# Expert rows scattered by token from GpSimd, layer-1 scores as three fp32r products, sparsemax clipping on ScalarE for seven of eight chunks

## The chip, the cores and the metric

The program runs on one core of one Trainium2 chip. The metric is the device time of one execution in microseconds. Engines are named as in the profile: PE (TensorE matmul), PEld (its weight loads), DVE (VectorE), ACT (ScalarE), POOL (GpSimd), SP (SyncE, which here only issues DMAs).

## What is computed

Two transformer layers over x of shape (2, 2048, 256), so 4096 tokens of 256 numbers. Cut to what matters:

```
xn = layernorm(x)
x  = x + attention(xn)            # 16 heads of 16, 4 kv heads, causal, through latents
       + moe(xn)                  # 8 experts, top 2, room for 1280 rows each; a row that finds no room gives 0
xn = layernorm(x)
x  = x + pattern_attention(xn)    # per head: scores against 32 fixed keys, then sparsemax(z) = max(z - tau, 0)
       + moe_ffn(xn)              # 8 experts of 128 plus a shared one of 256, all computed densely
```

In `moe` each token's two results are weighted by its gates and added. In `sparsemax`, tau comes from the sorted scores of the head: tau = max over k of (sum of the k largest - 1)/k.

## The kernel before

The program is one sequence of blocks; a block ends when all engines have come to its end. `latents` makes q, k, v. `attention` works on 16 head pairs; between its tiles ACT, PE and POOL prepare the weights of layer 1 (among them `to_scores`, the matrix that turns a normalised token into its 16 x 32 scores), DVE computes the routing, and POOL writes each token's row to its two slots in `buf` (`dispatch`, L743; 64 indirect DMAs of 128 rows). POOL also masks the causal tiles there (L754).

`experts` (blocks of 256 rows, 5 per expert, 40 in all, counted m) has per block: PE transposes (L1465), `hidden` (L1474, four pieces f = 0 to 3), `output` of the block before (L1484, between pieces 1 and 2). ACT applies the gelu (L1523) and rounds h to fp32r (`high`, L1527), POOL computes the rest (`hT` low part, L1516), and PE's `output(m)` waits for all four low parts. ACT copies the result out of PSUM (`keep`, L1532) and issues one DMA of 256 consecutive rows to `expert_out` (`store`, L1536). Nothing else is on POOL.

`mixing` (16 steps of 256 tokens, counted t) forms x1 = x + attention projection + gates times the two expert rows, its layernorm and the router's logits. POOL gathers the expert rows, 64 indirect DMAs (L1714), up to three steps ahead. PE: transposes of the attention output (`turn`, L1727), `project` (L1738), `route` (L1748), `logits` (L1757). ACT: copy of the transposes (L1779), square root (L1784), normalisation (L1788), columns (L1794). DVE: `total` (L1812 adds x; L1817 and L1824 add the gated rows), statistics, `choose`. SP loads x (L1695) and stores x1 (L1701).

`layer1` works on 8 chunks c of 512 tokens; each chunk has 10 expert pieces i (two shared, eight routed). Per piece PE does `up` (L2079, L2084, L2089), `down` of the piece before (L2105), and in pieces 1 to 4 also `turn(c-1, i-1)` ahead of `up` (L2053: four transposes of the clipped scores z) and `mix(c-1, i-1)` behind it (L2064); in pieces 6 to 9 it does the scores of the next chunk (L2042: two fp32 matmuls). ACT in a piece: `turned` (L2146, a Relu out of PSUM), `silu` (L2170), `mixed` (L2151). DVE sorts the chunk's scores (L2223, L2225; 28 steps of 1.2 us), finds tau (L2236 to L2250), and subtracts tau from all of z in one instruction (L2253); besides, it multiplies (`hidden`, L2261) and adds the bias to new scores (`keep_scores`, L2204). All three engines execute in program order, so a waiting instruction holds back what stands behind it. `turn` waits for `over_ready`, which L2253 raises. The order of DVE's sort steps over the pieces comes from a table of costs (`ITEMS`). `finish` projects the result and adds it.

Of the kernel before, what the change touches and what calls it, by code (L numbers as in the profile page):

```python
# [40 lines left out]
SLOTS = NX * CAP  # L41
NPAT = 32
# [59 lines left out]
def latents(nc, d, s):  # L102

    with ExitStack() as ctx:  # L104
# [31 lines left out]
        turned_in += [s["first_rows"][:, u].rearrange("p t e -> p (t e)") for u in range(2)]  # L136
# [336 lines left out]
def attention(nc, d, s):  # L473

    with ExitStack() as ctx:
# [16 lines left out]
        k2 = s["first_rows"][:].rearrange("p i t e -> p (i t e)").bitcast(BF16)  # L492
# [14 lines left out]
        xrow = [[sb(f"xrow{i}{k}", [P, E]) for k in range(2)] for i in range(2)]  # L507
# [13 lines left out]
        zeros = scratch(E)  # L521
# [12 lines left out]
        loc, within, drop, slot, slot_low, slot_put, kept = (scratch(KT) for _ in range(7))  # L534
        FAR = float(1 << 20)
# [40 lines left out]
        pats_in = sem("pats_in")  # L576
        small_in = sem("small_in")
# [82 lines left out]
        def _(sp):  # L660
# [39 lines left out]
            sp.dma_start(below, d["c_below"]).then_inc(routing_in, 16)  # L700
            for n in range(HPAIRS):
                last = n == HPAIRS - 1
                max_store(n, 1, PER_A * HPAIRS + 2 if last else PER_A * (n + 1) + M1_SLOT + 2)
                if n + 2 < HPAIRS:
                    load(n + 2)
                if not last:
                    max_store(n + 1, 0, PER_A * (n + 1) + M0_SLOT + 2)
            assert HPAIRS % 3 == 1
# [11 lines left out]
        def _(pool):  # L720

            pool.memset(zeros, 0.0).then_inc(ones_ready, 1)
# [9 lines left out]
            def fetch(n):  # L732
                for w in range(2):
# [3 lines left out]
                    pool.dma_start(xrow[n % 2][w][:], d["xn"][t * P:(t + 1) * P]).then_inc(xrow_in[n % 2], 16)  # L737

            def dispatch(n):
                pool.wait_ge(xrow_in[n % 2], 32 * (n // 2 + 1))  # L740
                for w in range(2):
                    for c in (2 * n + w, TILES + 2 * n + w):
# [67 lines left out]
            blanks = d["buf"].rearrange("(a p r) e -> a p r e", p=P, r=8)  # L810
            for n in range(HPAIRS):
                for p in range(NPC):
                    if n == 0 and p % 4 == 0:
                        pool.dma_start(blanks[p // 4], zeros.unsqueeze(1).to_broadcast([P, 8, E])).then_inc(buf_blank, 16)
# [20 lines left out]
            for i in range(2):  # L835
                pool.wait_ge(put[i], 16 * 2 * TOPK * (HPAIRS // 2))

        @block.scalar
        def _(act):
# [63 lines left out]
            for k in range(EC):  # L903
                act.wait_ge(pe_step, at_pe[f"fold{k}"])
                st.did(act.copy(columns(s["to_scores"][:, k], E), pQ))
# [237 lines left out]
        def _(dve):  # L1143
# [9 lines left out]
            def choose(p):  # L1153
# [17 lines left out]
                elif p == 35:  # L1171
                    dve.wait_ge(routing_in, 32)
# [7 lines left out]
            def place(p):  # L1180
# [30 lines left out]
                elif p == 27:  # L1211
                    dve.wait_ge(route_step, 86)
                    dve.tensor_scalar(slot_low, slot, float(SLOTS - 1), None, ALU.min).then_inc(route_step, 1)
                    dve.tensor_tensor(slot_put, slot, drop, ALU.add).then_inc(route_step, 1)
                elif p == 28:
                    dve.wait_ge(route_step, 88)
                    dve.tensor_copy(s["slot_get"][:], slot_low).then_inc(route_step, 1)
                    dve.tensor_copy(s["slot_put"][:], slot_put).then_inc(route_step, 1)
# [121 lines left out]
def experts(nc, d, s):  # L1340
# [5 lines left out]
    with ExitStack() as ctx:  # L1346
# [16 lines left out]

        w_in = [[sb(f"w_in{i}{a}", [P, EC, 2 * F], F32R) for a in range(2)] for i in range(2)]
# [6 lines left out]
        y = [sb(f"y{i}", [P, RT, E]) for i in range(2)]  # L1371
# [16 lines left out]
        y_made = sem("y_made")  # L1388
        y_ready = sem("y_ready")
        y_stored = [sem(f"y_stored{i}") for i in range(2)]  # L1390
# [4 lines left out]
        rows_out = d["expert_out"].rearrange("(m t p) e -> m p t e", t=RT, p=P)  # L1395
# [19 lines left out]

        CUTS = len(pieces(0))
# [18 lines left out]
        def _(sp):  # L1435
# [5 lines left out]
            def rows(m, i):  # L1441
                wait(sp, xT_made, m - 1)
                sp.dma_start(x[i], one(rows_in, m)).then_inc(x_loaded[i], 16)
# [10 lines left out]
            with sp.Fori(0, ROUNDS - 1) as j:  # L1454
                round_(j, True)
            round_(ROUNDS - 1, False)
# [1148 lines left out]
```

## Time and profile before

| | us |
|---|---|
| median of 3 runs | 2149.48 (2141.78 to 2159.85) |
| profiled execution | 2140.49, its span 2138.8 |
| latents, attention | 0 to 1062 |
| experts | 1062 to 1442 |
| mixing | 1442 to 1565 |
| layer1 | 1565 to 2096 |
| finish | 2096 to 2139 |

Over the span PE is busy 92%, DVE 72%, ACT 48%, POOL 24%, at a mean granted TensorE clock of 0.966 of 2.4 GHz. A timeline row gives start, length, engine, line, operation, output<-input, count, and in brackets the idle time before and what ended it. "remote" and "issue" are ends of a wait that the profile puts down to no instruction of another engine.

### The profile page before, as it was taken

To read this page: it belongs to the slowest core of one execution; us is meant where nothing else is said; L and a number is where in the kernel's file an instruction comes from. 1 tells how busy PE (TensorE), PEld (TensorE's weight loads), DVE (VectorE), ACT (ScalarE), POOL (GpSimd) and SP (SyncE) were. 2 spreads that over 40 slices of the span, in tenths; PEclk is the share of its full clock that TensorE was granted. 3 is DMA by queue.
4 is the path that set the end of the run, shared out by engine and by line. 5 is a ranking of instruction groups with operands and counts; after the bars stand their busy time and mean duration, and the time that the engine had idled before them with its cause. 6 is when DMAs were issued, how large, how long until landed. Compare 5 with 4: busy or idle time off the path is not lost. (4 is left out here: it accounts for less than half of the span.)

```text
span 2138.8 us, 35073 instructions
## 1 busy us (share of the span) xinstructions
PE 1965.6 (92%) x11874; PEld 1193.9 (56%) x11874; DVE 1531.8 (72%) x3473; ACT 1036.2 (48%) x2246; POOL 515.9 (24%) x932
## 2 busy tenths in 40 slices
PE   7869999999999999999799999986678999999998
PEld 3433333333333333333299999985556777777776
DVE  6888988888888888888054333325578898988883
ACT  3436667677776767777744444433331122221112
POOL 4654123322222222222233333336400000000000
PEclk9989999999999999999999999997889999999998
DMA  5555111111110111110133222215410000000005
GB/s 194 182 176 203 58 39 57 56 40 41 40 35 33 39 42 43 44 43 11 54 99 101 89 84 88 90 40 175 135 50 20 1 20 20 21 20 20 10 11 162
DMA packets 111780, 143.69 MB, mean 67 GB/s; under 512 B 12152, under 2 KB 96768, under 8 KB 111232
## 3 DMA queue, kind: packets, MB, share of 16 engines
q1 hardware_dynamic: 87248, 98.09, 14.4%
q0 software_dynamic: 10400, 31.47, 4.3%
q10 hardware_dynamic: 13968, 12.06, 1.7%
q8 instruction: 88, 1.44, 0.3%
q14 instruction: 76, 0.62, 0.1%
HBM read 85.10 MB, written 56.10 MB: 66 GB/s over the span
## 5 line engine op out<-in xcount | busy, mean ns | idle before, releaser
L854 ACT ACTIVATE at_wt<-at_B 128x512 f32<-128x512 f32 (+3 forms) x1280 | 607.3, 537 | 255.6 <-PE at_B L953 238.0
L1259 DVE TENSOR_REDUCE at_piece_max<-at_A 128x1 f32<-128x512 f32 x768 | 488.1, 682 | 71.5 <-PE at_A L934 67.7
L971 PE MATMUL at_O<-at_wt,at_v 128*32 128x512 f32 (+3 forms) x2560 | 313.2, 542 | 0.0
L754 POOL TENSOR_SCALAR_AFFINE_SELECT at_wt<-at_wt 128x128 f32<-128x128 f32 x512 | 148.1, 294 | 630.3 <-ACT at_wt L854 621.7
L1256 DVE CUSTOM_DVE_ANT_0 at_junk<-at_A,s_hide 128x128 bf16<-128x128 f32 (+3 forms) x512 | 230.3, 487 | 63.6 <-PE at_A L934 62.7
L1474 PE MATMUL ex_H<-ex_xT,ex_w_in 128*128 128x256 f32 x1920 | 248.3, 286 | 4.0 <-DVE ex_xT L1581 4.0
L1474 PEld LDWEIGHTS ex_H<-ex_xT,ex_w_in 128*128 128x128 f32 x1920 | 237.5, 193 | 4.4 <-DVE ex_w_out L1586 4.4
L1595 DVE TENSOR_TENSOR ex_h<-ex_act_a,ex_H 128x256 f32<-128x256 f32 x160 | 66.8, 418 | 213.1 <-ACT ex_act_a L1523 213.0
L2170 ACT ACTIVATE l_act_g<-l_G 128x512 f32<-128x512 f32 x80 | 48.0, 600 | 305.7 <-PE l_G L2084 241.3
L934 PE MATMUL at_A<-s_k,s_q 96*128 96x512 bf16 (+2 forms) x480 | 165.3, 362 | 25.5 <-PEq L104 9.6
L1516 POOL TENSOR_TENSOR ex_hT<-ex_h,ex_hT 128x256 fp32r<-128x256 f32 x160 | 123.8, 778 | 254.2 <-ACT ex_hT L1527 254.2
L953 PE MATMUL at_B<-s_q,s_k 99*128 99x512 bf16 x480 | 160.2, 352 | 5.8 <-ACT at_wt L854 5.0
L2105 PE MATMUL l_D<-s_down,l_h 128*128 128x256 f32 x640 | 153.9, 383 | 2.8 <-DVE l_h L2261 2.8
L934 PE MATMUL at_A<-s_raw_out,s_raw_in 96*128 96x512 bf16 (+3 forms) x400 | 138.6, 355 | 7.1 <-DVE at_piece_max L1259 2.3
L934 PE MATMUL at_A<-s_first_rows,at_q 96*128 96x512 bf16 (+3 forms) x400 | 137.2, 351 | 7.4 <-DVE at_piece_max L1259 1.8
L2105 PEld LDWEIGHTS l_D<-s_down,l_h 128*128 128x128 f32 x640 | 120.1, 191 | 34.3 <-issue 13.2
L953 PE MATMUL at_B<-s_raw_in,s_raw_out 99*128 99x512 bf16 (+3 forms) x400 | 136.6, 348 | 2.1 <-ACT at_wt L854 1.9
L953 PE MATMUL at_B<-at_q,s_first_rows 99*128 99x512 bf16 (+3 forms) x400 | 136.4, 348 | 1.6 <-ACT at_wt L854 1.2
L2079 PE MATMUL l_G<-l_xp,s_gate_up 128*128 128x512 f32 x480 | 137.1, 420 | 0.0
L2089 PE MATMUL l_U<-l_xp,s_gate_up 128*128 128x512 f32 x480 | 130.1, 406 | 0.0
L2225 DVE TENSOR_TENSOR l_order<-l_order 128x1024 f32<-128x1024 f32 x104 | 127.1, 1222 | 1.9
L934 PEld LDWEIGHTS at_A<-s_k,s_q 96*128 96x128 bf16 x480 | 47.0, 98 | 143.0 <-DVE at_piece_max L1259 69.2
(275 smaller groups left out, 2881.2 us busy)
## 6 DMA issues: line engine op xcount, KB each, us to landing
buf<-at_room POOLq DMA_DIRECT2D x10, 1024.0 KB, 9.0
s_first_rows<-buf SPq DMA_DIRECT2D x40, 256.0 KB, 2.7
expert_out<-ex_y ACTq DMA_DIRECT2D x40, 256.0 KB, 2.2
s_raw_in<-in_W_in SPq DMA_DIRECT2D x8, 1024.0 KB
q_parts<-parts SPq DMA_DIRECT2D x16, 384.0 KB, 3.4
s_down<-in_x SPq DMA_DIRECT2D x8, 512.0 KB, 4.7
xn<-s_raw_in SPq DMA_DIRECT2D x8, 512.0 KB, 5.4
at_v<-v SPq DMA_DIRECT2D x16, 256.0 KB, 3.0
```

Source lines behind the costliest of these rows:

```text
L754: pool.affine_select(block_, block_, [[1, P]], ALU.is_ge, 0.0, base=0, channel_multiplier=-1).then_inc(hidden, 1)
L854: act.activation(wt[(HP * p + h) % NE_][:, q0:CH], pB_of(p, h, u)[:, q0:CH], ACT.Exp, scale=D ** -0.5).then_inc(wt_ready, 1)
L934: pe.matmul(pA[slot % NA][:, 0:w], q[n % 3][0:STACK, h, i * P:(i + 1) * P], k[n % 3][0:STACK, k0:k0 + w], start=True, stop=True).then_inc( ...
L953: pe.matmul(pB_of(p, h, u)[:, q0:CH], k[n % 3][:, kt * P:(kt + 1) * P], q[n % 3][:, h, j * CH + q0:(j + 1) * CH], start=True, stop=True).t ...
L971: pe.matmul(pO[j % 2][rows, q0:CH], vs[n % 3][:, kt // TPC, kt % TPC, :], wt[(HP * p + h) % NE_][:, q0:CH], start=kt < 2 and not late, sto ...
L1256: ins = dve.tensor_tensor_reduce(junk[(HP * i + h) % 4][:, 0:w], pA[slot % NA][:, 0:w], hide[:, CH - w:CH], 1.0, NEG, ALU.add, ALU.max, ac ...
L1259: ins = dve.tensor_reduce(top, pA[slot % NA][:, 0:w], AX.X, ALU.max)
L1474: ins = pe.matmul(pH[f][:, a, :], w_in[w][wq][:, k, cols], xT[i][xq][:, k, :], start=(n == 0), stop=(n == len(terms) - 1))
L2079: ins = pe.matmul(pG[i % 2][:], s[f"gate_up{b}"][:, e, k, :], xp[c % 2][:, a, k, :], start=(a, b, k) == steps[0], stop=(e >= NX and (a, b, ...
L2089: ins = pe.matmul(pU[i % 2][:], s[f"gate_up{b}"][:, e, EC + k, :], xp[c % 2][:, a, k, :], start=(a, b, k) == steps[0], stop=(a, b, k) == s ...
L2105: ins = pe.matmul(pD[t // 2][:, t % 2, :], h[i % 2][:, t * P:(t + 1) * P], s["down"][:, ORDER[i], :], start=False, stop=(i == MLPS - 1 and ...
L2225: dve.tensor_tensor(dv[:, :, 0:half], low, high_m, ALU.max).then_inc(sort_step, 1)
```

## The change

1. **Token numbers travel with the rows.** `buf` gets two columns more: in front the token number of the first choice or a far value, behind it the expert of the second choice. POOL writes both into the row before dispatch (two tiny copies per pair of blocks). In `experts` DVE computes from them, in two instructions on 128x2 (`find_target`), the row of `expert_out` (now one row per token and choice) where each result belongs. ACT's `store` goes; instead POOL issues two indirect DMAs per block, between its low parts 0 and 1 (`STORE_AT` is 1), after a wait for the copied result. `mixing` then reads plain rows by SP, and its 64 gathers on POOL go. Rows without a result are cleared in attention by eight 1 MB DMAs. The loops of SP, POOL and DVE in `experts` are written out.
2. **Scores from parts.** `to_scores` and the tokens' columns are each split into a rounded and a rest part in fp32r, and the scores are six fp32r matmuls instead of two fp32 ones. The rest of the columns costs DVE two instructions on 128x512 per chunk; ACT makes the columns in two instructions instead of eight, in piece 4. `to_scores` is split once, in `mixing` step 4 (ACT) and 5 (DVE).
3. **Clipping on ScalarE.** Tau is now kept negative. For all chunks but the last, DVE's subtraction goes; ACT does max(z - tau, 0) in place, one instruction per head and tile (128x32, tau as bias), 16 in a row for tile t of the chunk before, behind `mixed` of piece t (pieces 0 to 3). `turn(c, t)` waits for tile t's clips.
4. `mixed` of the second half lies in other memory; small semaphores are merged.

```diff
@@ experts, POOL (ACT's store is removed)
+            for m in range(PAIR * ROUNDS):
+                for f in range(FC):
+                    if f == STORE_AT and m:
+                        for t in range(RT):
+                            store(m - 1, t)
+                    pool.wait_ge(h_high, FC * m + f + 1)
+                    pool.tensor_tensor(hT[m % 2][1][:, f, :], h[m % 2][:, f, :],
@@ mixing, SP (the block of POOL is removed)
+            def load_rows(t):
+                wait(sp, sums, SUMS * (t - NR + 1))
+                for k in range(TOPK):
+                    sp.dma_start(ye[k][t % NR][:], ye_rows[k][t]).then_inc(rows_in[t % NR], 16)
@@ layer1, PE
-                for k in range(EC):
-                    ins = pe.matmul(pZ[:], xT_score[:, k, t, :], s["to_scores"][:, k, :],
+                for a, b, k in steps:
+                    ins = pe.matmul(pZ[:], xT_score[a][:, k, t, :], s[f"to_scores{b}"][:, k, :],
...
-                    pe.wait_ge(over_ready, c + 1)
+                pe.wait_ge(over_ready, TPC * c + t + 1)
@@ layer1, ACT
+            def over(c, t):
+                act.wait_ge(sort_step, SORT_STEPS * (c + 1))
+                for hd in range(H):
+                    cols = z[c % 2][:, t, hd * NPAT:(hd + 1) * NPAT]
+                    ins = act.activation(cols, cols, ACT.Relu, bias=tau[:, t * H + hd:t * H + hd + 1])
+                ins.then_inc(over_ready, 1)
...
                     if mixes:
                         mixed(c - 1, i - MIX)
-                    if c + 1 < NCH and i < EC:
-                        columns(c + 1, i)
+                    if c and i < TPC:
+                        over(c - 1, i)
+                    if c + 1 < NCH and i == COLS_AT:
+                        for k in range(EC):
+                            columns(c + 1, k)
@@ layer1, DVE
+            def score_lows(c, k):
+                dve.wait_ge(score_cols, EC * c + k + 1)
+                dve.tensor_tensor(score_view(1, k), score_rows(c, k), score_view(0, k).bitcast(F32),
+                                  ALU.subtract).then_inc(score_low, 1)
```

ACT's queue in `layer1` before, pieces 1 to 3 of a chunk (l_wT is the output of `turned`, l_act_g of `silu`, s_mixed of `mixed`):

```order
L2146 ACTIVATE l_wT<-l_Z 128x512 [waits l1_wT_made]
L2170 ACTIVATE l_act_g<-l_G 128x512 [waits l1_h_ready,l1_gate_made]
L2151 COPY s_mixed<-l_O 128x256 [waits l1_ao_made]
L2158 COPY l_xT_score<-s_attn 128x128 [waits l1_z_made]
L2158 COPY l_xT_score<-s_attn 128x128 x3
L2146 ACTIVATE l_wT<-l_Z 128x512 [waits l1_wT_made]
L2170 ACTIVATE l_act_g<-l_G 128x512 [waits l1_h_ready,l1_gate_made]
L2151 COPY s_mixed<-l_O 128x256 [waits l1_ao_made]
```

The same place in the changed kernel (L2206 is `turned`, L2238 `silu`, L2222 `mixed`, L2213 a clip):

```order
L2213 ACTIVATE l_z<-l_z,l_tau 128x32 [waits l1_sort_step]
L2213 ACTIVATE l_z<-l_z,l_tau 128x32 x15
L2206 ACTIVATE l_wT<-l_Z 128x512 [waits l1_wT_made]
L2238 ACTIVATE l_act_g<-l_G 128x512 [waits l1_h_ready,l1_gate_made]
L2222 COPY s_mixed_first<-l_O 128x256 [waits l1_ao_made]
L2213 ACTIVATE l_z<-l_z,l_tau 128x32 [waits l1_sort_step]
L2213 ACTIVATE l_z<-l_z,l_tau 128x32 x15
```

Sixteen clips now stand between `mixed` of one piece and `turned` of the next.

PE's queue at the same place in the changed kernel (L2124 is `mix`, L2165 `down`, L2113 `turn`, L2139 the gate half of `up`):

```order
L2124 MATMUL l_O<-s_values,l_wT 128x64 [waits l1_ao_ready,l1_wT_ready]
L2124 MATMUL l_O<-s_values,l_wT 128x64 x3
L2165 MATMUL l_D<-s_down,l_h 128x256 [waits l1_h_ready]
L2165 MATMUL l_D<-s_down,l_h 128x256 x3
L2113 MATMUL l_Z<-s_ident,l_z 128x128 [waits l1_wT_ready,l1_over_ready]
L2113 MATMUL l_Z<-s_ident,l_z 128x128 x3
L2139 MATMUL l_G<-l_xp,s_gate_up 128x512 [waits l1_act_ready]
```

Before, only the first `turn` of a chunk waited for `over_ready`; now each of the four does, and only `down` stands between `mix` and `turn`.

POOL's queue in `experts` in the changed kernel, a little more than two blocks (L1544 is `store`, L1555 the low parts):

```order
L1555 TENSOR_TENSOR ex_hT<-ex_h,ex_hT 128x256 [waits ex_h_high] x4
L1544 DMA expert_out<-ex_y,ex_target 8192x256 [waits ex_y_ready,ex_target_ready]
L1544 DMA expert_out<-ex_y,ex_target 8192x256
L1555 TENSOR_TENSOR ex_hT<-ex_h,ex_hT 128x256 [waits ex_h_high] x4
L1544 DMA expert_out<-ex_y,ex_target 8192x256 [waits ex_y_ready,ex_target_ready]
```

Before, the low parts stood there alone; now each fourth one is preceded by a wait for the result of the block before and two indirect issues.

## Rows read from the trace of the kernel before

**Rows 1.** Busy time by stretch: length, PE, PEld, DVE, ACT, POOL, clock, DMA, GB/s
```profile
1442.00:1565.00 123.00, 77.90 (x400) 65.19 (x400) 69.59 (x337) 39.05 (x82) 61.48 (x64) 0.78 0.47 139
1580.00:2075.00 495.00, 474.36 (x2313) 365.38 (x2311) 446.87 (x427) 100.86 (x203) 0.00 (x0) 0.99 0.04 14
```
**Rows 2.** Waits in mixing: total, times, longest
```profile
ACT mx_aT L1779 <- remote: 36.0, 7, 9.2
```
**Rows 3.** Timeline of DVE in mixing, first and last two steps
```profile
1452.73 0.69 DVE L1812 TENSOR_TENSOR mx_part<-mx_W,mx_x 128x512 f32<-128x512 f32 x1 [17.96 <-issue]
...
1548.95 0.68 DVE L1812 TENSOR_TENSOR mx_part<-mx_W,mx_x 128x512 f32<-128x512 f32 x1
1553.51 0.68 DVE L1812 TENSOR_TENSOR mx_part<-mx_W,mx_x 128x512 f32<-128x512 f32 x1
```
**Rows 4.** Timelines of PE, ACT and POOL in mixing around one such wait
```profile
1526.61 0.60 PE L1727 MATMUL mx_A<-s_ident,s_attn 128*128 128x128 f32 x4
...
1534.30 0.95 POOL L1714 DMA_INDIRECT mx_ye<-expert_out,s_slot_get  x1 [0.30 <-issue]
...
1537.34 0.59 ACT L1779 COPY mx_aT<-mx_A 128x512 f32<-128x512 f32 x1 [9.22 <-remote]
```
**Rows 5.** Timeline of layer1, pieces 0, 1, 3 and 4 of a chunk
```profile
1709.23 0.60 ACT L2170 ACTIVATE l_act_g<-l_G 128x512 f32<-128x512 f32 x1 [7.06 <-PE l_G L2079]
1712.15 0.60 PE L2053 MATMUL l_Z<-s_ident,l_z 128*128 128x128 f32 x4
...
1724.54 0.60 PE L2053 MATMUL l_Z<-s_ident,l_z 128*128 128x128 f32 x4
...
1729.12 0.37 ACT L2151 COPY s_mixed<-l_O 128x256 f32<-128x256 f32 x1 [1.70 <-PE l_O L2064]
...
1730.70 0.60 PE L2053 MATMUL l_Z<-s_ident,l_z 128*128 128x128 f32 x4
```
**Rows 6.** Timeline of ACT: four in-place instructions with a per-partition scale
```profile
1586.17 1.71 ACT L2186 ACTIVATE s_down<-s_down,l_mean 128x256 f32<-128x256 f32 x4 [4.59 <-DVE l_mean L2327]
```
**Rows 7.** Groups of instructions by form: line, engine, shapes, count, busy us, mean ns
```profile
L2186 ACT ACTIVATE s_down<-s_down,l_mean 128x256 f32<-128x256 f32 x4 | 1.7, 498 | 4.6 <-DVE l_mean L2327 4.6
L1784 ACT ACTIVATE mx_std<-mx_var_eps 128x2 f32<-128x2 f32 x16 | 3.3, 209 | 8.1 <-DVE mx_var_eps L1842 6.7 <-DVE mx_mean_var L1838 1.3
L2253 DVE TENSOR_TENSOR l_z<-l_z,l_tau 128x2048 f32<-128x2048 f32 x7 | 16.0, 2283 | 0.0
```
**Rows 8.** Busy time by stretch, around pauses of PE; columns as in rows 1
```profile
1433.91:1436.15 2.24, 0.00 (x0) 0.00 (x0) 0.42 (x1) 1.08 (x3) 1.49 (x3) 1.00 0.13 44
1436.15:1439.30 3.15, 3.14 (x24) 2.94 (x24) 0.00 (x0) 0.00 (x0) 0.00 (x0) 1.00 0.00 0
2073.58:2075.61 2.03, 0.00 (x1) 0.00 (x1) 2.03 (x3) 0.00 (x0) 0.00 (x0) 1.00 0.00 0
2077.60:2080.00 2.40, 1.71 (x8) 1.10 (x6) 1.44 (x3) 0.60 (x1) 0.00 (x0) 0.50 0.00 0
1625.34:1629.20 3.86, 3.86 (x5) 1.78 (x6) 0.58 (x2) 0.00 (x0) 0.00 (x0) 0.50 0.02 4
```
**Rows 9.** Timelines of layer1: scores, then `up`, at full clock
```profile
1613.33 1.88 PE L2042 MATMUL l_Z<-s_to_scores,l_xT_score 128*128 128x512 f32 x4
...
1616.58 1.75 PE L2079 MATMUL l_G<-l_xp,s_gate_up 128*128 128x512 f32 x6
```
**Rows 10.** Timelines of ACT, POOL and PE in experts, one block
```profile
1204.94 0.59 ACT L1532 COPY ex_y<-ex_Y 128x512 f32<-128x512 f32 x1 [2.31 <-PE ex_Y L1484]
1208.64 0.86 POOL L1516 TENSOR_TENSOR ex_hT<-ex_h,ex_hT 128x256 fp32r<-128x256 f32 x1 [0.88 <-ACT ex_hT L1527]
1210.81 3.04 PE L1484 MATMUL ex_Y<-ex_w_out,ex_hT 128*128 128x256 f32 x24
```
**Rows 11.** Timeline of POOL in attention: two indirect issues of `dispatch`
```profile
322.39 0.99 POOL L743 DMA_INDIRECT buf<-at_xrow,s_slot_put  x1 [0.44 <-issue]
323.68 0.97 POOL L743 DMA_INDIRECT buf<-at_xrow,s_slot_put  x1 [0.30 <-issue]
```

More of the change, by code:

```diff
@@ L41 @@
 SLOTS = NX * CAP
+FAR = float(1 << 20)
 NPAT = 32
@@ L506, in attention @@
         raw = [sb(f"raw{i}", [P, CH]) for i in range(2)]
-        xrow = [[sb(f"xrow{i}{k}", [P, E]) for k in range(2)] for i in range(2)]
+        xrow = [[sb(f"xrow{i}{k}", [P, E + 2]) for k in range(2)] for i in range(2)]
         KT = TOPK * TILES
@@ L533, in attention @@
         tile_count, tile_before = (scratch(KT * NX) for _ in range(2))
-        loc, within, drop, slot, slot_low, slot_put, kept = (scratch(KT) for _ in range(7))
-        FAR = float(1 << 20)
+        loc, within, drop, slot, slot_put, kept = (scratch(KT) for _ in range(6))
+        scores_raw = sb("scores_raw", [P, EC, H * NPAT])
         def half(i):
@@ L904, in _ @@
                 act.wait_ge(pe_step, at_pe[f"fold{k}"])
-                st.did(act.copy(columns(s["to_scores"][:, k], E), pQ))
+                st.did(act.copy(columns(scores_raw[:, k], E), pQ))
                 mlp_copy(4 + k)
@@ L1362, in experts @@
         raw_in, raw_out = s["raw_in"], s["raw_out"]
+        y = [sb(f"y{i}", [P, RT, E]) for i in range(2)]
         w_in = [[sb(f"w_in{i}{a}", [P, EC, 2 * F], F32R) for a in range(2)] for i in range(2)]
@@ L1388, in experts @@
         y_made = sem("y_made")
+        target_ready = sem("target_ready")
         y_ready = sem("y_ready")
-        y_stored = [sem(f"y_stored{i}") for i in range(2)]
+        y_stored = s["y_stored"]
         sums_inverse = sem("sums_inverse")
@@ L1452, in round_ @@
                         weights(2 * j + i // PER + 1)
-            with sp.Fori(0, ROUNDS - 1) as j:
-                round_(j, True)
-            round_(ROUNDS - 1, False)
+            for j in range(ROUNDS):
+                round_(j, j + 1 < ROUNDS)
         @block.tensor
@@ L1558, in round_ @@
                             keep(m - 1, 1 - b)
-                        if f == 2 and not (first and i == 0):
-                            store(m - 1, 1 - b)
                         if f == 2:
@@ L1572, in _ @@
             keep(PAIR * ROUNDS - 1, 1)
-            store(PAIR * ROUNDS - 1, 1)
-            for i in range(2):
-                act.wait_ge(y_stored[i], 16 * (PAIR // 2 * ROUNDS))
         @block.vector
@@ L1597, in round_ @@
                             xT_rest(m + 1, 1 - b)
+                        if f == 1 and not (last and i == PAIR - 1):
+                            find_target(m + 1, (m + 1) % 8)
                         if f == 2:
@@ L1619, in _ @@
             xT_rest(0, 0)
-            round_(0, True, False)
-            with dve.Fori(1, ROUNDS - 1) as j:
-                round_(j, False, False)
-            round_(ROUNDS - 1, False, True)
+            find_target(0, 0)
+            for j in range(ROUNDS):
+                round_(j, j == 0, j == ROUNDS - 1)
 def mixing(nc, d, s):
@@ L2175, in _ @@
             for k in range(TOPK):
-                act.activation(score[:, k], s["top"][:, :, k], ACT.Sigmoid).then_inc(scored, 1)
+                act.activation(score[:, k], s["top"][:, :, k], ACT.Sigmoid).then_inc(act_scaled, 1)
             for c in range(NCH):
@@ L2332, in _ @@
             dve.memset(ones[:], 1.0).then_inc(ones_ready, 1)
+            for k in range(EC):
+                score_lows(0, k)
             pick()
@@ L2489, in _ @@
                 add(t, t)
-            with dve.Fori(1, ROUNDS - 1) as j:
+            for j in range(1, ROUNDS - 1):
                 for u in range(2):
@@ L2523, in build @@
         keep("route", [P, EC, NX])
-        keep("to_scores", [P, EC, H * NPAT])
         keep("score_bias", [P, H * NPAT])
@@ L2544, in build @@
             experts(nc, d, s)
+        for a in range(2):
+            keep(f"to_scores{a}", [P, EC, H * NPAT], F32R)
         keep("top", [P, TILES, 8])
@@ L2547, in build @@
         mixing(nc, d, s)
-        keep("mixed", [P, TILES, E])
+        keep("mixed_first", [P, TILES // B, E])
+        s["mixed"] = (s["mixed_first"], normal_rows(s)[:, 0:TILES // B])
         layer1(nc, d, s)
```

201 lines of the change are left out of this document (125 added, 76 removed).

## The prediction

> **What bounds the kernel now.** I first read the busy times by stretch. In layer1 PE works 474.36 of 495.00 us at a granted clock of 0.99, DVE 446.87 and ACT only 100.86 [rows 1]: PE sets the time, and whatever makes PE wait is added to it. Mixing is different: in its 123.00 us no engine is busy for more than 77.90 (PE, at a clock of 0.78) and DVE has 69.59 [rows 1], so waits set its time. The waits of the stretch then say which: ACT's copy of the transposes (L1779) stood 36.0 us in 7 waits, the longest 9.2, for something that the profile calls "remote" [rows 2]. The timeline around the longest shows PE done with the transposes at 1526.61 + 0.60 = 1527.21, while ACT copies them only at 1537.34. In between POOL issues gathers, the last from 1534.30 to 1535.25, and ACT starts 2.1 us behind its end [rows 4]. I take it that ACT is held back while POOL issues a burst of gathers. The row does not prove it, and a rival below prices the opposite.
>
> **Mixing: the gathers go.** DVE's `total` starts its 16 steps from 1452.73 to 1553.51 [rows 3]: 100.8 us for 15 steps, 6.72 each. The last step, after the last gather, took 1553.51 - 1548.95 = 4.56 [rows 3], and DVE's own work is 69.59/16 = 4.35 a step [rows 1], so 4.56 is near what DVE allows. Fifteen steps of 4.56 are 68.4, which takes off 32.4. The split of `to_scores` puts back about one copy of 0.59 (nearest row [rows 4]) and one subtraction of 0.68 (nearest row [rows 3]). That leaves some -31, and I take **-30**. The bytes stay: 139 GB/s over 123 us [rows 1] is 1.07 MB a step, so a step of 4.56 asks for 234 GB/s, at a DMA share of 0.47 x 123/(16 x 4.56) = 0.79. That is not full, but close enough to keep me from expecting more. Bounds: 0 if the waits were not the gathers', and -34 if the start gains as well.
>
> **Experts: the stores move to POOL.** No row here shows an indirect DMA in a burst of two beside these low parts. The nearest are `dispatch`'s issues: 0.44 idle + 0.99, then 0.30 + 0.97, so 2.70 us for both [rows 11]. ACT has copied the result at 1204.94 + 0.59 = 1205.53. Behind it the two issues reach 1208.23, and the three low parts that stand after them, at 0.86 or less, reach 1210.81 at the latest. PE starts the next `output`, which waits for them, at 1210.81 [rows 10]. The margin is thus nil to small in such a block. I take **+3** over the 40 blocks. The bounds are 0 (the low parts take less than 0.86) and +39 (1 us in every block, about one more issue). The 8 clearing transfers and two extra tiny copies in attention lie beside PE's work there. I price them at **+1** (0 to 3).
>
> **Layer1: the clips.** This is the largest term. The trace has no 128x32 instruction with a pointer for bias. Nearest is L2186, in place with a pointer for scale: four of 128x256 end after 1.71 us and each is 498 ns long [rows 6, 7], so one starts (1.71 - 0.498)/3 = 0.404 after another. Copies of 512 and 256 columns last 0.59 and 0.37 [rows 4, 5]: 0.86 ns a column, so 224 columns fewer take off 0.193. That gives 0.21 from start to start and 0.305 for the last, so 16 clips need 15 x 0.21 + 0.305 = **3.46 us**. Lower bound: L1784 takes 209 ns for 2 columns [rows 7]; less the overlap of 0.094 (0.498 - 0.404) and with 0.026 for 30 columns more it is 0.14 a clip, or 2.4 us for 16. Upper bound: no overlap, 0.305 a clip, 4.9 us.
>
> Where do they lie? In piece 3 `turn` starts at 1724.54 and the `mixed` behind it at 1729.12, ending at 1729.49, which is 4.95 after `turn`. The next `turn` is at 1730.70, 6.16 after the last [rows 5]. Now `turn` must have the 16 clips of its tile, which ACT begins after `mixed` (I use +4.84, since the next instruction starts before a copy has wholly ended). They end at +8.30, and with the wait's 0.05 PE starts at +8.35 instead of +6.16: **2.19 us of PE wait**, in pieces 2, 3 and 4. In piece 0 no `mixed` stands ahead: `silu` starts at 1709.23, the clips after 0.5 and end at 1713.19, against `turn` at 1712.15 [rows 5], so 1.08. Queued behind the waiting `turn` is all of PE's next piece, and behind the clips ACT's `turned` and `silu`. So nothing catches up: 3 x 2.19 + 1.08 = 7.65 a chunk, and over seven chunks **+54**. The bounds of a clip make it 3 x 1.1 = 3.3 a chunk, **+22** (clips of 2.4 us), or 13.4 a chunk, **+94** (clips of 4.9 us).
>
> What DVE loses in return, 7 subtractions of 2.28, 16.0 us in all [rows 7], is worth nothing while PE waits for ACT. The cover of that zero is the wait itself: with cheap clips it would be worth little too, since DVE has 446.87 of 495. The 14 new instructions for the rests of the columns are 14 x 0.68 = 9.5 us on DVE (size from [rows 3]), less than it saves. Only the first chunk, with nothing ahead, shows them: **+1**.
>
> The Trainium skill bears on this term. "ScalarE: Activation LUTs", section "Rules for kernel authors", wants relu, max and add on VectorE and not on ScalarE. The trace agrees on the work: DVE does all of it in 16.0 us, ACT would need 448 x 0.21 = 94. By that rule part 3 is a loss whatever else the change brings.
>
> **Layer1: the scores.** Two fp32 score matmuls (four passes of 512) last 1.88 us, six fp32r matmuls of 512 last 1.75 [rows 9]: -0.13 for each of about 30 tiles, **-4**.
>
> **Layer1: the clock.** Each of the 21 waits of 2.19 leaves PE idle that long. The profile has both answers to such a pause. After one of 2.03 us that ends at 2075.61 the granted clock is 0.50 in 2077.60 to 2080.00; after one of 2.24 that ends at 1436.15 it is 1.00 [rows 8]. Half clock, the level of 1.2 GHz, stands for 3.86 us of full work at another place [rows 8] and costs half of that, 1.9. I take it for 7 in 10 of the waits: 21 x 0.7 x 1.9 = **+28**, between 0 and +40.
>
> **Sum.** +1 +3 -30 +54 +1 -4 +28 = +53. The profiled execution took 2140.49, so 2193.5. The median of the runs, 2149.48, is 9 above it; I add half of that: **2198 us**.
>
> **The rivals.**
> - *Forecast*: waits of about 2.2 us in front of `turn`, most of them with half clock behind. Chance 0.50, own range 2180 to 2215.
> - *The clock stays up*: the pauses are there, but 1.00 is granted behind them, as after 1436.15 [rows 8]. 2198 - 28 = 2170. Against it speaks the pause of 2.03 and that 21 alike are unlikely all to be spared. Chance 0.18.
> - *Faster*: the clips overlap so well that `turn` does not wait. Its place is the gap of 6.16 - 4.84 = 1.3 us between `mixed` and the next `turn`. At 16 clips in 1.3 us (0.07 each) nothing is lost, and the sum is +1 +3 -30 +1 -4 = -29: 2111.5, with the same half of 9 2116. The point at which it decides is the wait per chunk that eats 29 us, 29/7 = 4.1 or 1.4 a piece: clips of 2.7 us, 0.16 each. The lower bound of 0.14 [rows 7] would still give 2138. For it speaks that bound, against it the pointer row [rows 6]. Chance 0.12.
> - *The change does not speed mixing*: ACT's waits are not the gathers'; something else of that stretch, such as the transfers themselves, holds it. Then 2198 + 30 = 2228. For it: the profile says "remote" and names no engine; against it: the wait's end 2.1 us behind the burst's [rows 4]. Chance 0.12.
> - *POOL becomes the bound of experts*: an indirect issue there takes longer than `dispatch`'s, and each `output` waits 1 us more: 2198 - 3 + 39 = 2234. For it speaks the nil margin [rows 10, 11], against it that POOL was idle before each low part. Chance 0.08.
>
> **How the numbers follow.** About 1%, 21 us, is what a measurement of this kernel can tell from no change. Slower by more than that are the forecast, the unsped mixing and the bound experts, 0.70; a little of the forecast's lower tail, 0.02, falls within 1%: 0.68. Within 1% is the case of the steady clock (2170, just inside) with that tail: 0.20. Faster: 0.12. The range runs from 2155 (steady clock and clips somewhat shorter) to 2240 (unsped mixing or bound experts). It leaves out the faster case and the far ends of clips without overlap, which is under 2 in 10.
>
> **What would show it.** Right: in layer1 of the changed kernel PE's first transposes of z wait for ACT's L2213, about 28 times, some 54 us in all; a clip is near 0.3 long and starts 0.21 after the one before; the clock of 1580 to 2075's counterpart falls below 0.97; mixing takes 93 us in place of 123, and ACT has no "remote" wait above 2 us there; the stretch of experts grows by less than 5. Wrong in part: "remote" waits remain in mixing though POOL issues nothing; PE waits in experts for POOL's low part; `turn` waits, yet the clock stays at 0.99. Wrong altogether: no wait for L2213, because the clips take less than 1.3 us. Most of all the forecast hangs on 0.21: each 0.01 of it is 0.15 us for each of 28 tiles, 4 us.

## The result: 2209.5 us, and the profile after

| | before | after |
|---|---|---|
| median of 10 runs, us | 2148.8 (2141.8 to 2159.9) | 2209.5 (2203.7 to 2213.7) |
| span of the profiled execution | 2138.8 | 2211.2 |
| experts, from the first to the last copy of a result | 353.0 | 370.0 |
| from there to the first `total` of mixing | 13.4 | 19.0 |
| first to last `total` of mixing | 100.8 | 70.9 |
| layer1, first to last instruction | 527.3 | 607.8 |
| finish | 43.3 | 42.3 |

The changed kernel is slower: its time is 1.028 times that of before, 95% interval 1.026 to 1.030. The medians lie 60.7 us apart and the two profiled spans 72.4, because the profiled execution of before was faster (2140.5 us) than all ten of its runs. The first and the last copy of a result in experts give the first line of the table. In the timeline of ACT they stand, for the kernel before, as

```profile
1086.33 0.59 ACT L1532 COPY ex_y<-ex_Y 128x512 f32<-128x512 f32 x1 [1.36 <-PE ex_Y L1484]
...
1439.33 0.59 ACT L1532 COPY ex_y<-ex_Y 128x512 f32<-128x512 f32 x1 [4.11 <-PE ex_Y L1484]
```

and for the changed kernel, with DVE's first and last `total` (L1859) of mixing, as

```profile
1086.57 0.59 ACT L1573 COPY ex_y<-ex_Y 128x512 f32<-128x512 f32 x1 [1.36 <-PE ex_Y L1512]
...
1456.59 0.59 ACT L1573 COPY ex_y<-ex_Y 128x512 f32<-128x512 f32 x1 [6.36 <-PE ex_Y L1512]
...
1475.55 0.69 DVE L1859 TENSOR_TENSOR mx_part<-mx_W,mx_x 128x512 f32<-128x512 f32 x1 [25.75 <-PE mx_W L1782]
...
1546.45 0.68 DVE L1859 TENSOR_TENSOR mx_part<-mx_W,mx_x 128x512 f32<-128x512 f32 x1
```

The busy times by stretch, for mixing and for layer1 of the changed kernel (length, PE, PEld, DVE, ACT, POOL, clock, DMA share, GB/s), answer to [rows 1]:

```profile
1459.00:1558.00 99.00, 68.84 (x400) 58.36 (x400) 70.16 (x338) 40.32 (x83) 0.98 (x2) 0.85 0.57 179
1558.00:2166.00 608.00, 518.76 (x2452) 409.43 (x2452) 457.81 (x450) 201.88 (x624) 0.00 (x0) 0.93 0.05 16
```

Mixing is shorter and no wait of ACT is put down to "remote" in it any more. In layer1 ACT's work has nearly doubled (111 us before, 202 now), the clock is 0.93 instead of 0.97, and PE, busy 519 of 608 us, has waits that it did not have. The waits of layer1 say which (total, times, longest):

```profile
PE l_Z L2113 <- ACT l_z L2213: 42.0, 22, 2.1
PE l_Z L2102 <- DVE l_xT_score L2343: 24.7, 8, 6.3
PE l_Z L2102 <- DVE l_z L2275: 9.0, 10, 1.0
PE l_Z L2113 <- issue: 8.6, 7, 2.6
```

L2113 is `turn`, L2213 a clip, L2102 a score matmul. The last row belongs to the clips as well, but for its longest wait of 2.6, which stands behind the last chunk: the others, 0.99 each, stand where the first tile of a chunk is turned. The clips themselves are one group (count, busy us, mean ns, idle time ahead):

```profile
L2213 ACT ACTIVATE l_z<-l_z,l_tau 128x32 f32<-128x32 f32 x448 | 98.0, 310 | 0.0
```

And this is one piece in the timeline, the answer to [rows 5]:

```profile
1735.64 0.37 ACT L2222 COPY s_mixed_first<-l_O 128x256 f32<-128x256 f32 x1 [1.70 <-PE l_O L2124]
1735.91 3.50 ACT L2213 ACTIVATE l_z<-l_z,l_tau 128x32 f32<-128x32 f32 x16
...
1739.46 1.11 PE L2113 MATMUL l_Z<-s_ident,l_z 128*128 128x128 f32 x4 [2.08 <-ACT l_z L2213]
1740.23 2.85 PE L2139 MATMUL l_G<-l_xp,s_gate_up 128*128 128x512 f32 x6
```

Sixteen clips last 3.50 us, and `turn` starts 0.05 behind them, 2.08 us late. The matmuls behind it run at half clock, the level of 1.2 GHz: six of `up` that lasted 1.65 to 1.75 at full clock last 2.85 here.

### The profile page after: what moved, and what is told of

Its sections match the earlier page's. It is cut to its first block and busy times, and to the rows that moved or that the text cites. A ratio compares the mean times of both kernels' runs of the same rounds, so it can differ in the third digit from the quotient of the medians.

```text
span 2211.2 us, 35482 instructions
## 1 busy us (share of the span) xinstructions
PE 1983.6 (90%) x11938; PEld 1216.9 (55%) x11938; DVE 1563.9 (71%) x3561; ACT 1127.3 (51%) x2647; POOL 548.3 (25%) x990
## 5 line engine op out<-in xcount | busy, mean ns | idle before, releaser
L2238 ACT ACTIVATE l_act_g<-l_G 128x512 f32<-128x512 f32 x80 | 47.9, 599 | 307.5 <-PE l_G L2144 246.2
L2165 PE MATMUL l_D<-s_down,l_h 128*128 128x256 f32 x640 | 156.2, 388 | 1.5 <-DVE l_h L2331 1.4
L2139 PE MATMUL l_G<-l_xp,s_gate_up 128*128 128x512 f32 x480 | 145.8, 441 | 0.0
L2331 DVE TENSOR_TENSOR l_h<-l_act_g,l_U 128x512 f32<-128x512 f32 x80 | 54.7, 683 | 126.7 <-PE l_U L2149 66.7
L2149 PE MATMUL l_U<-l_xp,s_gate_up 128*128 128x512 f32 x480 | 137.7, 424 | 0.0
L1512 PE MATMUL ex_Y<-ex_w_out,ex_hT 128*128 128x256 f32 x960 | 126.4, 288 | 11.0 <-POOL ex_hT L1555 10.3
L2165 PEld LDWEIGHTS l_D<-s_down,l_h 128*128 128x128 f32 x640 | 122.8, 195 | 22.2 <-DVE l_h L2331 2.8
L1555 POOL TENSOR_TENSOR ex_hT<-ex_h,ex_hT 128x256 fp32r<-128x256 f32 x160 | 118.5, 770 | 54.4 <-ACT ex_hT L1568 53.5
## 6 DMA issues: line engine op xcount, KB each, us to landing
buf<-at_room POOLq DMA_DIRECT2D x10, 1032.0 KB, 13.4
```

Of the source, the lines that this page charges most:

```text
L1512: ins = pe.matmul(pY[i][:, t, :], hT[i][hq][:, f, t * P:(t + 1) * P], w_out[w][wq][:, f, :], start=(n == 0), stop=(n == len(terms) - 1))
L2139: ins = pe.matmul(pG[i % 2][:], s[f"gate_up{b}"][:, e, k, :], xp[c % 2][:, a, k, :], start=(a, b, k) == steps[0], stop=(e >= NX and (a, b, ...
L2149: ins = pe.matmul(pU[i % 2][:], s[f"gate_up{b}"][:, e, EC + k, :], xp[c % 2][:, a, k, :], start=(a, b, k) == steps[0], stop=(a, b, k) == s ...
L2165: ins = pe.matmul(pD[t // 2][:, t % 2, :], h[i % 2][:, t * P:(t + 1) * P], s["down"][:, ORDER[i], :], start=False, stop=(i == MLPS - 1 and ...
```

## The experiments

The layer1 spans below are from the first to the last instruction of layer1 in the profile of each run. Each ratio is to runs of the kernel before on the same chip and the same occasion. These runs had medians of 2155.7 us (beside the clips back on DVE, the clips alone, half of the clips, part 1 alone), 2157.7 us (clips in another place, both rests in piece 4, late stores, small groups of gathers) and 2148.9 us (the last three experiments). Between occasions the ratios are therefore the safer comparison, and differences of a few microseconds mean nothing.

### The clips back on DVE

```diff
-                                                     (SORTS + 4, 2.3), (SORTS + 5, 2.3)]
+                                                     (SORTS + 4, 2.3), (SORTS + 5, 2.3), (SORTS + 6, 2.3)]
...
-                    if c and i < TPC:
-                        over(c - 1, i)
...
-                if c == NCH - 1:
-                    threshold(c, LAST - SORTS)
```

> The changed kernel with part 3 undone alone: DVE subtracts tau for all chunks again (2.28 us each), ACT has no clips. Theory W (each turn waits for ACT's clips, 6.85 us a chunk, and the pauses let the clock fall 12 times at about 1.6 us): layer1 loses 7 x 6.85 + 12 x 1.6 = 67 us, time about 2143 us, no wait at turn. Rival S (the loss of layer1 comes from the new scores and their parts; the waits at turn only show where other slack went): 2195 us or more.

Measured: 2143.2 us, ratio 0.995 (0.994 to 0.997). Layer1 lasts 534.7 us instead of 607.8, PE has no wait at `turn`, and the clock of layer1 is back at 0.97. Theory W had said 2143. Part 3 thus costs layer1 73 us: PE stands idle for 46 us less here, and is busy for 27 us less (491.6 instead of 518.8). Parts 1 and 2 together are slightly faster than before.

### The clips alone

The kernel before with ACT's `over` in the same place (behind `mixed`, ahead of the columns), `turn` waiting for each tile and tau negative.

```diff
-                    pe.wait_ge(over_ready, c + 1)
...
+                pe.wait_ge(over_ready, TPC * c + t + 1)
...
+                    if c and i < TPC:
+                        over(c - 1, i)
                     if c + 1 < NCH and i < EC:
                         columns(c + 1, i)
```

> The kernel before with part 3 alone: 448 clips on ACT, placed as in the changed kernel. Theory W: the same waits of 6.85 us a chunk and about 19 us of low clock, and up to 2.6 us a chunk more because two column copies of 1.3 us stand behind the clips in pieces 0 and 1: 2149 + 48 + 19 = 2216, up to 2234 us. Rival S: 2149 to 2165 us.

Measured: 2218.8 us, ratio 1.030 (1.028 to 1.032). Layer1 lasts 588.1 us (527.3 before), and PE's waits for clips are the same as in the changed kernel, 42.0 us in 22 times. So 61 of the 73 us come from the clips and their place alone. The other 12 appear only together with parts 1 and 2, and no run takes them apart.

### Half of the clips

```diff
-                for hd in range(H):
+                for hd in range(H // 2):
```

> The changed kernel with clips for the first 8 of 16 heads only, so part of the computation is left out: half of ACT's work there, 1.75 us less a tile. Theory W (what counts is what reaches beyond the room of 1.3 to 1.8 us ahead of turn): the waits of 2.08, 2.07, 1.70 and 0.99 fall to 0.33, 0.32, 0 and 0, the clock stays up behind them: 6.2 x 7 + 19 = 62 less, about 2147 us. Rival L (the cost goes with the number of clips): half of 67 less, 2176 us.

Measured: 2152.8 us, ratio 0.999 (0.997 to 1.001). Layer1 lasts 544.1 us. Half of the clips take away 64 us of layer1 (57 us between the two medians, 63 by the ratios), not 33. PE's waits for clips fall from 42.0 to this:

```profile
PE l_Z L2113 <- ACT l_z L2213: 5.3, 14, 0.4
```

The cost is no price per clip. It is what stands out beyond the room ahead of `turn`, and rival L falls. (This kernel leaves out half of the clipping, so its results are not those of the reference.)

### The clips in another place

The same 448 clips: in piece 0 ahead of `silu`, in pieces 1 to 3 between `silu` and `mixed`.

```diff
+                    if c and i == 0:
+                        over(c - 1, 0)
                     silu(c, i)
+                    if c and 0 < i < TPC:
+                        over(c - 1, i)
...
-                    if c and i < TPC:
-                        over(c - 1, i)
```

> The changed kernel with the clips of a tile moved ahead on ACT: in piece 0 ahead of silu, in pieces 1 to 3 between silu and mixed instead of behind mixed. The same 448 clips. Theory W: silu ends 2.9 us behind turn's start and 16 clips of 0.21 end 3.5 us later, at 6.4 to 6.5 against a turn at 6.2: waits of 0.3 or less in place of 1.70, 2.08 and 2.07, none for the first tile, and the clock stays up behind them. That is 7 x 5.9 + 19 = 60 less than the changed kernel, about 2150 us. A rival by which ACT's clips slow the chunk by their number or their use of memory and not by their place gives no more than 10 less, 2200 us.

Measured: 2141.5 us, ratio 0.993 (0.992 to 0.995), 68 us less than the changed kernel. Layer1 lasts 541.9 us, 66 less. Its timeline shows why: clips start behind `silu`, end at 1713.87, and `turn` follows with 0.06.

```profile
1710.38 3.49 ACT L2213 ACTIVATE l_z<-l_z,l_tau 128x32 f32<-128x32 f32 x16
1711.15 1.00 PE L2124 MATMUL l_O<-s_values,l_wT 128*128 128x64 f32 x8
1711.99 1.95 PE L2165 MATMUL l_D<-s_down,l_h 128*128 128x256 f32 x8
1713.78 0.35 ACT L2222 COPY s_mixed_first<-l_O 128x256 f32<-128x256 f32 x1
1713.93 0.66 PE L2113 MATMUL l_Z<-s_ident,l_z 128*128 128x128 f32 x4
```

`mixed` starts 1.6 us after `mix` has ended, where it followed at once before, and nobody waits for it. The amount of work on ACT is the same, so the rival by the number of clips falls too. Against the kernel with the clips on DVE (0.995) the time is not different beyond the intervals. In the two profiles, though, layer1 is 7 us longer here (541.9 against 534.7): here the clock fell behind all six waits of 2.35 us ahead of the scores, there behind four of six waits of 2.1 us.

### Part 1 alone

```diff
-                steps = [(a, b, k) for a, b in TERMS for k in range(EC)]
+                steps = [(0, 0, k) for k in range(EC)]
...
-                    dve.tensor_tensor(s["to_scores1"][:], scores_raw[:], s["to_scores0"][:].bitcast(F32), ALU.subtract)
...
-                        score_lows(c + 1, SCORE_LOWS.index(i))
```

with `xT_score` and `to_scores0` in f32, on the kernel that has the clips on DVE.

> Part 1 alone: rows scattered by token, scores by two fp32 matmuls, clips by DVE. By the trace of the changed kernel experts with its tail costs 17 us more than before and mixing 24 less: theory W gives about 2142 us (ratio 0.997), layer1 as before (528 us from its first to its last instruction). If the columns made in piece 4 by two instructions disturb the chunk, it is 2150 or more. A rival by which the mixing gain depends on the other parts gives 2160.

Measured: 2132.9 us, ratio 0.991 (0.989 to 0.993), 9 us better than expected (0.991 against 0.997 by the ratio). Why is not shown; attention is a candidate (see behind the sum of the terms below). Layer1 lasts 525.6 us here and 534.7 with parts 1 and 2, so part 2 costs 9 us. The groups of the score matmuls and of the new subtraction, in the run with the clips back on DVE (parts 1 and 2), show it:

```profile
L2102 PE MATMUL l_Z<-s_to_scores,l_xT_score 128*128 128x512 f32 x192 | 57.2, 437 | 36.7 <-DVE l_xT_score L2341 23.7 <-DVE l_z L2273 13.0
L2341 DVE TENSOR_TENSOR l_xT_score<-s_attn,l_xT_score 128x512 fp32r<-128x512 f32 x16 | 16.3, 1024 | 0.8 <-ACT l_xT_score L2227 0.8
```

With part 1 alone PE's wait ahead of the scores is

```profile
PE l_Z L2102 <- DVE l_z L2273: 21.7, 17, 5.0
```

and 3.2 us once for ACT's columns, 24.9 in all. With part 2 PE waits 12 us more ahead of the scores (36.7), and is busy 3 us less in layer1 (491.6 against 494.8). The score matmuls alone became 8 us shorter (57.2 against 65.5), but the clock fell behind four of the new waits, and each fall costs 1.7 us (worked out below). The new subtraction takes 1.02 us, not the 0.68 of other instructions on 128x512.

### Both rests of the columns in piece 4

```diff
-        COLS_AT, SCORE_LOWS = 4, (4, 5)
+        COLS_AT, SCORE_LOWS = 4, (4, 4)
...
-                    if c + 1 < NCH and i in SCORE_LOWS:
-                        score_lows(c + 1, SCORE_LOWS.index(i))
+                    if c + 1 < NCH and i == SCORE_LOWS[0]:
+                        for k in range(EC):
+                            score_lows(c + 1, k)
```

> Parts 1 and 2 (clips by DVE), with both rests of the columns computed at the end of piece 4 instead of one in piece 4 and one in piece 5. Parts 1 and 2 took 2143, part 1 alone 2133. Theory D (the 10 us come from PE's wait of about 2.3 us a chunk for the second rest ahead of the first score tile): the wait for the second rest goes, 2143 - 7 x 1.5 = about 2133 us, and the keep_scores wait of before comes back in part. Rival E (DVE's additional 2.0 us a chunk bind, wherever they stand): 2141 to 2145 us.

Measured: 2141.5 us, ratio 0.992 (0.990 to 0.995); with one rest in piece 4 and one in piece 5 it was 0.995 (0.994 to 0.997). Theory D had wanted 2133, 0.990 by the ratio, so the time leaves both theories open. The waits decide. PE's waits ahead of the scores have only changed their releaser:

```profile
PE l_Z L2102 <- DVE l_z L2273: 33.2, 17, 5.8
...
PE l_Z L2102 <- DVE l_xT_score L2341: 5.8, 2, 4.3
```

They add up to 39.0 us, where they were 36.7. DVE has 2.05 us more to do in a chunk, and in the stretch with the scores it is DVE that PE waits for, wherever the two instructions stand. Layer1 lasts 540.8 us, not less than the 534.7 with the rests apart. Theory E holds.

### The stores behind the four low parts

Part 1 alone, and POOL issues the two stores of block m - 1 behind the low parts of block m.

```diff
-                    if f == STORE_AT and m:
-                        for t in range(RT):
-                            store(m - 1, t)
...
+                if m:
+                    for t in range(RT):
+                        store(m - 1, t)
```

> Part 1 alone (as the run with the rows only), with both stores of a block issued behind its four low parts on POOL instead of between the first and the second. There the blocks that hold weight cuts took 9.6 us instead of 9.07 (24 of 40), the others 9.1 to 9.2. Theory P (the next output waits for the three low parts behind the two issues): blocks return to 9.07, 0.5 x 24 + 0.1 x 15 = 13 to 14 us less, 2119 us. Rival Q (the scattered writes slow the engines or the row loads, wherever they are issued): experts stay, 2130 us or more; or the stores then hold back the first low part of the next block, with a new wait.

Measured: 2109.9 us, ratio 0.978 (0.975 to 0.982). This is the fastest kernel of the study: 2.2% below before. It is also better than expected, 23 us below part 1 alone (on another occasion; by the ratios 27). From the first to the last copy of a result experts take 353.1 us, as before:

```profile
1083.91 0.59 ACT L1573 COPY ex_y<-ex_Y 128x512 f32<-128x512 f32 x1 [1.37 <-PE ex_Y L1512]
...
1437.04 0.59 ACT L1573 COPY ex_y<-ex_Y 128x512 f32<-128x512 f32 x1 [4.12 <-PE ex_Y L1512]
```

and PE's waits for low parts in experts fall from 10.3 us in 25 times to

```profile
PE ex_Y L1512 <- POOL ex_hT L1552: 2.3, 1, 2.3
```

The scattered writes themselves cost the engines nothing there. Their place in POOL's queue did. In the profiles that is 17 us of experts. The two profiled spans differ by 19: besides the 17, attention ended 6 us earlier in this one, and mixing and layer1 lasted 4 us longer, all in code that the edit doesn't touch. So 17 us is what the place is shown to be worth, and the rest of the 23 is not explained.

### What the place did

This is the place in a block with weight cuts, in the changed kernel:

```profile
1211.87 0.59 ACT L1573 COPY ex_y<-ex_Y 128x512 f32<-128x512 f32 x1 [2.84 <-PE ex_Y L1512]
1213.29 0.99 POOL L1544 DMA_INDIRECT expert_out<-ex_y,ex_target  x1 [3.43 <-ACT ex_y L1573]
1214.59 1.38 POOL L1544 DMA_INDIRECT expert_out<-ex_y,ex_target  x1 [0.30 <-issue]
1215.97 2.15 POOL L1555 TENSOR_TENSOR ex_hT<-ex_h,ex_hT 128x256 fp32r<-128x256 f32 x3
1218.17 1.10 PE L1512 MATMUL ex_Y<-ex_w_out,ex_hT 128*128 128x256 f32 x7 [0.26 <-POOL ex_hT L1555]
```

From the end of the copy (1212.46) to the end of the second issue it is 3.51 us here, where the prediction had 2.70: the first issue starts 0.83 behind the copy, not 0.44, and the second lasts 1.38. The blocks with cuts, and a few others, take 9.6 us from copy to copy instead of 9.07 (some 10.0 instead of 9.3), the rest 9.1 to 9.2. The long issues go with the weight cuts on DVE: all 21 of the 80 issues that lasted over 1.3 us overlap a subtraction of the cuts (L1626), and none of the other 59 does. With the stores behind the low parts no issue overlaps a cut and none lasts over 1.27 us. Why they are slower there, no run shows.

### Gathers in small groups

The kernel before; POOL waits for the four gathers of a step before it issues the next.

```diff
                 wait(pool, sums, SUMS * (t - NR + 1))
+                if t:
+                    pool.wait_ge(rows_in[(t - 1) % NR], 64 * ((t - 1) // NR + 1))
```

> The kernel before, with GpSimd waiting in mixing until the four gathers of one step have landed before it issues the next four. Same gathers, same bytes, no bursts of eight or twelve. Theory G (ACT is held back while POOL issues long bursts of gathers): ACT's remote waits fall from 36 us to under 8, the mixing steps come near 5 us each, and the time falls by 10 to 25 us, 2125 to 2140. Rival T (the waits come from the transfers or from something else in the stretch): the waits remain, 2149 or more. If pacing makes the rows late, DVE waits for them instead and the time tells nothing; then ACT's remote waits decide.

Measured: 2163.3 us, ratio 1.002 (1.000 to 1.004). The time tells nothing, as foreseen: the rows are now late. But ACT's "remote" waits, 36.0 us in 7 times before [rows 2], are gone from the waits of mixing; the largest ones are

```profile
ACT mx_std L1786 <- DVE mx_var_eps L1844: 47.8, 11, 6.2
DVE mx_part L1819 <- DMA mx_ye<-expert_out,s_slot_get: 44.6, 14, 4.8
```

Nothing but the spacing of the gathers was changed, so it was their long bursts (up to 16 in a row) that held ACT back. A second thing comes out: POOL starts gathers 1.25 us apart, 5.0 us for the four of a step, and their last is issued 2.8 us before the next group can start. With waits between the groups a step takes about 7.5 us.

### The plain rows from POOL's queue

Part 1 with the stores late, and in mixing

```diff
-                    sp.dma_start(ye[k][t % NR][:], ye_rows[k][t]).then_inc(rows_in[t % NR], 16)
+                    pool.dma_start(ye[k][t % NR][:], ye_rows[k][t]).then_inc(rows_in[t % NR], 16)
```

> Part 1 with the stores late (2110 us), but mixing loads its plain rows by GpSimd's queue instead of SP's: 32 plain transfers of 256 KB, up to six in a row. Theory G (it is the indirect gathers, 12 in a row, that hold ACT back): no remote wait of ACT, mixing as before this edit, 2107 to 2115 us. Rival H (any run of transfers issued by GpSimd holds ACT back): remote waits of several us return and mixing is 10 us or more longer.

Measured: 2115.4 us, ratio 0.984 (0.981 to 0.986). ACT has no "remote" wait, and mixing lasts 90.0 us from its first to its last instruction (88.5 with SP). Rival H falls for what ran here: six plain transfers in a row at the start and pairs after that do not hold ACT back. A run of 8 to 16 plain transfers, as long as the bursts of gathers, was not tried. What exactly ACT waited for while the gathers ran, the profile calls "remote" and no run here resolves.

### Clips early, with part 1 and late stores

The two edits are those shown above, with fp32 scores and ACT's clips kept.

> Part 1 with the stores late (2110 us) and the clips on ACT, placed early; fp32 scores. Theory N (what is taken from DVE is worth nothing, since PE sets the pace of a chunk, and the clips still make turn wait a little): 2110 + 2 to 7 = 2112 to 2117 us. Rival F (DVE's 2.28 us a chunk were on the path through the waits for kept scores, 21.6 us in 17 times): 7 x 1 to 2 less, 2096 to 2103 us.

Measured: 2113.5 us, ratio 0.983 (0.982 to 0.985). PE's wait for kept scores falls from 21.6 to 11.0 us and layer1 from 528.2 to 522.7. No matmul of `turn` waits for clips, only its weight loads do (14 times, at most 0.4 us). The time is not below the 2109.9 us (0.978) of the same kernel with DVE's subtraction. The two ran on different occasions and their intervals touch, so all that follows is that clips on ACT, placed well, bring no visible gain here. Theory N gave the time, though on an occasion on which the kernel before was 9 us faster. Its reason holds only in part: DVE's time was worth 5 us of layer1 in this profile.

### All three parts mended

The changed kernel with the edits of the three sections on clips in another place, both rests in piece 4, and stores behind the four low parts.

> All three parts, each mended: clips ahead of mixed, stores behind the four low parts, both rests of the columns in piece 4. If the effects add: clips early alone 2141, less 23 for the stores (2133 to 2110 on part 1) and 2 for the rests, 2116 us. If part 3 frees DVE for the rests: less, 2110 us or below.

Measured: 2126.5 us, ratio 0.991 (0.988 to 0.993). It beats the kernel before, but by less than part 1 with late stores does, and it misses the expected 2116 by 10 us. The late stores are worth 17 us in its profile too (experts 353.2), not the 23 that the expectation took from the times. Layer1 lasts 537.7 us: the fp32r scores keep their cost (PE waits 25.8 us for kept scores and 5.2 for the rests), and DVE's freed 2.28 us a chunk do not pay for it.

## Why the prediction was right, point by point

The predicted 2198 stands against 2209.5, inside the range, on the predicted side and by the predicted cause: PE waits in front of `turn` for the clips, most of the 2.1 us waits have half clock behind them, and mixing gives back 30 us. Two smaller terms failed, scores and experts. The terms of the sum fared like this, against the differences of the two profiles:

- **Clips, +54: right.** Measured 6.85 us of wait a chunk (0.99, 1.70, 2.08 and 2.07, where 1.08 and three times 2.19 were foreseen), 48 us in seven chunks. A clip is 310 ns and 16 take 3.50 us, where 305 and 3.46 had been worked out from [rows 6] and [rows 7]. A per-column price taken from two sizes of one kind of instruction carried down to 32 columns. The wait of 1.70 is shorter because the second tile's `mixed` has a longer piece behind it: `down` starts there with two bias matmuls.
- **Clock, +28: right in kind.** Here are the busy times by stretch of 6 us that begin at the end of a pause of PE: after pauses of 1.70, 2.08, 2.08 and 2.34 us of one chunk.

```profile
1869.81:1875.81 6.00, 6.00 (x36) 5.08 (x36) 3.22 (x4) 2.58 (x9) 0.00 (x0) 1.00 0.01 1
1878.25:1884.25 6.00, 6.00 (x29) 4.79 (x29) 1.35 (x2) 1.20 (x2) 0.00 (x0) 0.72 0.00 0
1888.26:1894.26 6.00, 6.00 (x29) 4.79 (x29) 0.59 (x1) 1.20 (x2) 0.00 (x0) 0.72 0.01 3
1906.45:1912.45 6.00, 6.00 (x20) 4.82 (x20) 5.77 (x6) 0.00 (x0) 0.00 (x0) 0.72 0.00 0
```

  In three of them the level of 1.2 GHz stands for part of the time, and PE is busy throughout, so a fall costs 6 x 0.28 = 1.7 us. Of the 21 pauses ahead of `turn` in pieces 2 to 4, the clock fell behind 12, never behind the seven of 1.70 us: 20 us, less than 28. Four further falls, behind PE's pauses of 2.34 us ahead of the scores, bring it to 27. The prediction had no such pauses, so the near match of the total is luck in part.
- **Scores, -4: the sign was wrong.** The score matmuls became 8 us shorter, twice what was foreseen, but part 2 as a whole costs layer1 9. The step that failed is the one that called DVE's 14 new instructions covered by what DVE saves: each lasts 1.02 us and not 0.68, and they stand in the pieces where PE already waited for DVE (18.8 us before, at `keep_scores`). The prediction looked at the sum of DVE's work in a chunk and not at that stretch.
- **Mixing, -30: right.** The 15 steps lasted 70.9 us instead of 100.8, 4.73 each against 4.56 foreseen.
- **Experts, +3: too small, +17.** The nil margin had been seen and [rows 10, 11] had the pieces of it, but the price of missing it was taken as 3 us over all blocks. A margin of nil and a pair of issues that is done 0.8 us later than assumed give some 0.5 us in more than half of the blocks, and 2.3 us in the last. This was, in a milder form, the rival "POOL becomes the bound of experts", and the prediction's sign of being wrong in part (PE waits in experts for POOL's low part) is there: 10.3 us in 25 waits.
- **Not in the sum: +6 between experts and mixing.** The last stores are now POOL's. ACT's last copy ends at 1457.18, POOL issues until 1460.28, and the first instruction of mixing follows at 1467.13, 6.85 us later; what fills that time the profile does not show. Before, ACT issued one plain transfer at 1439.94 and mixing began at 1442.57.

In sum: 17 + 6 - 30 + 80 - 1 = 72 us between the two spans, where 53 had been worked out. In layer1 the terms 54 + 28 - 4 + 1 = 79 were foreseen and 80 measured. PE's idle time grew by 60 us (48 ahead of `turn`, 11 ahead of the scores), its busy time by 20 (27 of low clock, less 7 of work). The total is nearer than its parts: the clips and the falls behind them came to 68 instead of 82, and the scores, with their own four falls, to about +11 instead of -3.

Attention was priced at +1, and in the two profiles experts begin at the same time (first instruction at 1066.0 and 1066.1 us). But the profile of before was an unusually fast execution. The two other profiles with the attention of before reach experts at 1081.6 and 1086.6 us, the ten with the changed attention all between 1062.9 and 1072.2. So attention with its end may have become some 10 us shorter, which would fit the medians being only 60.7 us apart. No run was made to test this, and the cause is open.

**The rivals.** The steady clock and the free clips did not come. The unsped mixing did not either, and the paced gathers show that the bursts had been the cause. Of the rule of the Trainium skill ("ScalarE: Activation LUTs", section "Rules for kernel authors", relu, max and add on VectorE), the runs say this: with the clips where the change puts them it holds by 66 us (2209.5 against 2143.2). With the clips moved by one instruction it decides nothing that the times can tell (ratios 0.993 and 0.995). ACT's 98 us of clips against DVE's 16 are real in both, and hidden in one.

## What to carry to other kernels

Work that moves to an idle engine still has a place in that engine's queue. Ask what must be done by when: the same 448 instructions cost 66 us behind `mixed` and nothing that the times can tell ahead of it, and two DMA issues per block cost 17 us between low parts and nothing behind them. A margin that the trace puts at nil is to be priced as missed, per block, and not averaged away. And a change of three parts is worth taking apart, since here one part, mended in one place, gives -2.2% where the whole gave +2.8%.

## What the runs showed of the chip beyond that

- A burst of indirect gathers issued by GpSimd held back ScalarE, which shared no data with it: 36.0 us in 7 waits before, none with groups of four that are waited for, and none with plain transfers on the same queue (at most six in a row).
- Indirect issues in experts lasted 0.97 to 1.49 us each, against 0.97 to 1.08 for the 64 of attention; the 21 above 1.3 us are those that overlap DVE's weight cuts. The first of a pair started 0.83 us behind the copy that released it.
- A subtraction of 128x512 f32 to fp32r that reads and writes a transposed view took 1.02 us, against 0.68 for the plain ones of this size.
- In layer1 of the changed kernel, after pauses of 2.07 to 2.09 us the clock fell 12 times in 14, after pauses of 1.70 us not once in 7, and after the pauses of 2.34 us ahead of the scores 4 times in 6.
